# Two groups of heads share one bank of values in an unmasked attention kernel

## The edit

Value strips are 18 columns per head and tile of keys. A group with an even number has its values and its ones in columns 0 to 8, one with an odd number in 9 to 17, and the other half is zero. The products of two groups accumulate in one bank; its copy, its transposes and its division run once for the two. The masked attention keeps its strips.

```diff
         KW = KEY_W if special else SEQ
-        VALS = FIXED_VALS if special else TPB * HG * VC
+        VALS, CW = (FIXED_VALS, VC) if special else (TPB * HG * 2 * VC, 2 * VC)
         xn = ph.sb("xn", [P, 2, TPB, D], F32)
...
             else:
-                dve.memset(strips[:], 1.0).then_inc(setup, 1)
+                dve.memset(strips[:], 0.0).then_inc(setup, 1)
+                dve.wait_ge(setup, 1)
+                for u in range(2):
+                    for g in range(G):
+                        one = VC * (g % 2) + HD
+                        dve.memset(strips[:, u, g].rearrange("p (t j c) -> p t j c", t=TPB, j=HG)
+                                   [:, :, :, one:one + 1], 1.0)
...
                     for z, g in enumerate(groups):
-                        last = dve.tensor_tensor(strips[0:rows, u, g, 0:tiles * HG * VC]
-                                                 .rearrange("p (t j c) -> p t j c", t=tiles, j=HG)[:, :, :, 0:HD],
+                        first = 0 if special else VC * (g % 2)
+                        last = dve.tensor_tensor(strips[0:rows, u, g, 0:tiles * HG * CW]
+                                                 .rearrange("p (t j c) -> p t j c", t=tiles, j=HG)
+                                                 [:, :, :, first:first + HD],
                                                  product[:, z],
...
         ks = [ph.sb(f"ks{v}", [P, PAIRS, SEQ], BF16) for v in range(NBUF)]
-        vs = [ph.sb(f"vs{v}", [P, TPB, HG, VC], F32) for v in range(NBUF)]
+        vs = [ph.sb(f"vs{v}", [P, TPB, HG, 2 * VC], F32) for v in range(NBUF)]
         neg_max = ph.sb("neg_max", [P, NBUF, 2, PAIRS, TPB], F32)
...
         ctx_sb = ph.sb("ctx_sb", [P, SEQ], F32)
-        den = ph.sb("den", [P, 2, TPB, HG], F32)
+        den = ph.sb("den", [P, 2, TPB, HG, 2], F32)
         p_max = ph.ps("p_max", [P, 2, 2, SEQ])
...
+        def closes(k, c):
+
+            return c % 2 == 0 and inside(k, c, -1)
+
+        def pair(k, c):
+            return 2 * k + c // 2 - 1
+
         def inside(k, c, m):
...
             def normalise(k, c):
-                n, v, use = at(k, c, -1)
+                n, (_, v, use) = pair(k, c), at(k, c, -1)
                 turned = p_max[:, slot(c, TURN), 0].rearrange("p (t j w) -> p t j w", t=TPB, j=HG)
                 dve.wait_ge(ctx_turned, n + 1)
-                dve.tensor_scalar(den[:, 0], turned[:, :, :, HD], EPS_DEN, None, ALU.max).then_inc(norm_step, 1)
+                dve.tensor_scalar(den[:, 0], turned[:, :, :, HD:2 * VC:VC], EPS_DEN, None, ALU.max)\
+                   .then_inc(norm_step, 1)
                 dve.wait_ge(norm_step, 2 * n + 1)
...
                 dve.wait_ge(norm_step, 2 * n + 2)
-                dst = ctx_out[:].rearrange("p (b t) c -> p b t c", t=TPB)[:, use, :, v * HG * HD:(v + 1) * HG * HD]
-                dve.tensor_tensor(dst.rearrange("p t (j d) -> p t j d", j=HG), turned[:, :, :, 0:HD],
-                                  den[:, 1].rearrange("p t (j o) -> p t j o", o=1)
-                                  .to_broadcast([P, TPB, HG, HD]), ALU.mult).then_inc(normalised, 1)
+                for z in range(2):
+                    group = v - 1 + z
+                    dst = ctx_out[:].rearrange("p (b t) c -> p b t c", t=TPB)[:, use, :,
+                                                                               group * HG * HD:(group + 1) * HG * HD]
+                    last = dve.tensor_tensor(dst.rearrange("p t (j d) -> p t j d", j=HG),
+                                             turned[:, :, :, VC * z:VC * z + HD],
+                                             den[:, 1, :, :, z:z + 1].to_broadcast([P, TPB, HG, HD]), ALU.mult)
+                last.then_inc(normalised, 1)
...
                 for m in range(MAXU):
-                    if m == TURN and inside(k, c, -1):
+                    if m == TURN and closes(k, c):
                         normalise(k, c)
...
             def copy_ctx(k, c):
-                n, _, _ = at(k, c, -1)
-                act.wait_ge(products, TPB * (n + 1))
-                wait(act, ctx_turned, n)
+                act.wait_ge(products, TPB * at(k, c)[0])
+                wait(act, ctx_turned, pair(k, c))
                 act.copy(ctx_sb[:], p_ctx[:]).then_inc(ctx_copied, 1)
...
                         act.activation(probs[:, e % NP, :], p_sc[:, bank(c, e), :], ACT.Exp).then_inc(exps, 1)
-                    if e == 4 and inside(k, c, -1):
+                    if e == 4 and closes(k, c):
                         copy_ctx(k, c)
...
                 if m == TURN + 1:
-                    if inside(k, c, -1):
-                        pe.wait_ge(normalised, at(k, c, -1)[0] + 1)
+                    if closes(k, c):
+                        pe.wait_ge(normalised, pair(k, c) + 1)
                     if inside(k, c, 1):
...
                 pe.wait_ge(exps, EXPS * n + HG * (kt + 1))
-                if kt == 0:
-                    wait(pe, ctx_copied, n)
+                first = kt == 0 and v % 2 == 0
+                if first:
+                    wait(pe, ctx_copied, (pair(k, c) + 1))
                 for j in range(HG):
-                    last = pe.matmul(p_ctx[VW * j:VW * j + VC, :], vs[v][:, kt, j, :],
-                                     probs[:, exp_place(kt, j) % NP, :], start=(kt == 0), stop=(kt == TPB - 1))
+                    last = pe.matmul(p_ctx[VW * j:VW * j + 2 * VC, :], vs[v][:, kt, j, :],
+                                     probs[:, exp_place(kt, j) % NP, :], start=first, stop=(kt == TPB - 1),
+                                     skip_group_check=True)
                 last.then_inc(products, 1)
...
                     pe.wait_ge(max_done, MAXU * NG)
-                    wait(pe, normalised, at(k, c, -1)[0])
+                    if closes(k, c):
+                        wait(pe, normalised, pair(k, c))
                 if inside(k, c, 1):
...
                                  identity_bf[:]).then_inc(rows_ready, 1)
-                if inside(k, c, -1):
-                    pe.wait_ge(ctx_copied, at(k, c, -1)[0] + 1)
+                if closes(k, c):
+                    pe.wait_ge(ctx_copied, pair(k, c) + 1)
                     for t in range(TPB):
...
                     nc.dram_tensor(f"v_strips{z}", [NG, P, values], F32, kind="Internal").ap())
-                   for z, (width, values) in enumerate([(SEQ, TPB * HG * VC), (KEY_W, FIXED_VALS)])]
+                   for z, (width, values) in enumerate([(SEQ, TPB * HG * 2 * VC), (KEY_W, FIXED_VALS)])]
```

## The program it belongs to

```python
qkv = x_n @ W_qkv + b_qkv                       # x_n: 16 x 512 x 128
scores = jnp.einsum('bhqd,bhkd->bhqk', q, k) * SCALE
scores = scores - jnp.max(scores, axis=-1, keepdims=True)
attn = jnp.exp(scores)
attn = attn / jnp.maximum(jnp.sum(attn, axis=-1, keepdims=True), 1e-12)
ctx = jnp.einsum('bhqk,bhkd->bhqd', attn, v)
```

## The kernel as it stood

| what | before |
|---|---|
| median of 3 runs | 2537.64 us (2536.07 to 2538.49) |
| the profiled execution | 2537.36 us |
| its span in the trace | 2535.6 us |
| TensorE, busy share of the span | 76% |
| VectorE | 65% |
| ScalarE | 50% |
| GpSimd | 20% |

### Its profile

How to read it: one execution, slowest core, us unless ns; L and a number is a source line. 1 busy time by engine, 2 the same in 40 slices (tenths; PEclk the granted TensorE clock), 3 DMA queues, 4 the chain that set the end, 5 groups by cost and what they waited for, 6 DMA issues and landing times. The chain is left out here.

```text
span 2535.6 us, 51754 instructions
## 1 busy us (share of the span) xinstructions
PE 1932.6 (76%) x15116; PEld 1017.1 (40%) x15116; DVE 1636.3 (65%) x3384; ACT 1273.4 (50%) x2501; POOL 502.6 (20%) x943
## 2 busy tenths in 40 slices
PE   2648888888888857499927579898988986639994
PEld 1402111111111136266615435555555554626662
DVE  5778888888888855644455465656566565664443
ACT  2637777777777742033314345555555544203331
POOL 1400000000000000466514400000000000035661
PEclk9969999999999995699968779999999999759997
DMA  6921111111111100411127811111111110041115
GB/s 181 298 62 45 40 43 40 42 40 42 41 42 41 32 0 1 80 43 42 42 80 232 252 50 56 53 53 55 52 54 53 55 51 10 0 74 40 43 42 148
DMA packets 158600, 168.09 MB, mean 66 GB/s; under 512 B 21759, under 2 KB 132095, under 8 KB 158510
## 3 DMA queue, kind: packets, MB, share of 16 engines
q1 hardware_dynamic: 149805, 148.96, 20.9%
q0 software_dynamic: 8704, 17.98, 2.8%
HBM read 89.38 MB, written 75.91 MB: 65 GB/s over the span
## 5 line engine op out<-in xcount | busy, mean ns | idle before, releaser
L898 DVE TENSOR_REDUCE Aa_neg_max<-Aa_p_max 128x2 f32<-128x1024 f32 x512 | 608.4, 1222 | 89.4 <-PE Aa_p_max L993 89.2
L966 ACT ACTIVATE Aa_probs<-Aa_p_sc 128x512 f32<-128x512 f32 x1024 | 558.8, 603 | 159.3 <-PE Aa_p_sc L1004 159.2
L623 ACT ACTIVATE Ba_probs<-Ba_p_sc 128x256 f32<-128x256 f32 (+3 forms) x512 | 217.6, 440 | 130.1 <-PE Ba_p_sc L687 116.6
L1016 PE MATMUL Aa_p_ctx<-Aa_probs,Aa_vs 128*9 128x512 f32 x2048 | 268.6, 596 | 11.3 <-ACT Aa_ctx_sb L957 11.1
L1004 PE MATMUL Aa_p_sc<-Aa_qs,Aa_ks 51*128 51x512 bf16 x1024 | 199.0, 385 | 102.3 <-ACT Aa_probs L966 102.3
L993 PE MATMUL Aa_p_max<-Aa_ks,Aa_qs 48*128 48x512 bf16 x1024 | 201.5, 391 | 61.1 <-DVE Aa_neg_max L898 34.2
L541 DVE TENSOR_REDUCE Ba_neg_max<-Ba_p_max 128x1 f32<-128x128 f32 (+3 forms) x512 | 217.7, 484 | 40.0 <-PE Ba_p_max L660 39.9
L535 DVE TENSOR_REDUCE Ba_neg_max<-Ba_p_max 110x3 f32<-110x399 f32 (+1 forms) x256 | 128.7, 503 | 175.3 <-PE Ba_p_max L651 175.3
L659 PE MATMUL Ba_p_max<-Ba_ks,Ba_qs 108*128 108x128 bf16 (+3 forms) x512 | 139.3, 312 | 58.8 <-DVE Ba_neg_max L541 33.1
L993 PEld LDWEIGHTS Aa_p_max<-Aa_ks,Aa_qs 48*128 48x128 bf16 x1024 | 49.8, 94 | 324.2 <-issue 142.3
L617 ACT ACTIVATE Ba_probs<-Ba_p_sc 110x512 f32<-110x512 f32 (+1 forms) x160 | 95.3, 597 | 160.8 <-PE Ba_p_sc L679 129.8
(11 more groups left out here) (356 smaller groups left out, 3708.2 us busy)
## 6 DMA issues: line engine op xcount, KB each, us to landing
Aa_ks<-k_rows SPq DMA_DIRECT2D x128, 96.0 KB
v_strips<-Bp_strips SPq DMA_DIRECT2D x16, 616.0 KB, 5.4
k_rows<-Bp_parts SPq DMA_DIRECT2D x16, 436.5 KB, 3.6
Ba_ks<-k_rows SPq DMA_DIRECT2D x32, 218.2 KB
q_rows<-Ap_parts SPq DMA_DIRECT2D x16, 384.0 KB, 2.6
k_rows<-Ap_parts SPq DMA_DIRECT2D x16, 384.0 KB, 2.7
Aa_qs<-q_rows SPq DMA_DIRECT2D x128, 48.0 KB
q_rows<-Bp_parts SPq DMA_DIRECT2D x16, 384.0 KB, 2.7
```

Of the source, the lines that this page charges most:

```text
L623: act.activation(probs[:, prob(v, s), first:SEQ], p_sc[:, bank(v, s), first:SEQ], ACT.Exp)\
L898: dve.tensor_reduce(neg_max[:, v, :, m // TPB, m % TPB], p_max[:, slot(c, m + (m >= TURN))], AX.X, ALU.max, negate=True).then_inc(max_done, 1)
L966: act.activation(probs[:, e % NP, :], p_sc[:, bank(c, e), :], ACT.Exp).then_inc(exps, 1)
L1016: last = pe.matmul(p_ctx[VW * j:VW * j + VC, :], vs[v][:, kt, j, :], probs[:, exp_place(kt, j) % NP, :], start=(kt == 0), stop=(kt == TPB ...
```

## Measured

Change in run time: -0.33%.

The median is 2529.51 us (2526.26 to 2538.44) against 2537.42 us before, 20 runs each: ratio 0.9967, with a 95% interval from 0.9958 to 0.9977, so by the ratio 8.4 us faster (5.8 to 10.7; the medians differ by 7.9). The profiled execution of the changed kernel took 2533.53 us, 4 us more than its median; its span is 2531.7 us.

What follows compares the result with a forecast made beforehand. The prediction took DMA engines as the projection's limit and reductions' cadence and waits as setting attention rounds; 12 + 1.5 - 16.6 + 1, about -2 us, gave 2536 us, range 2522 to 2549.

Steps and rivals of the forecast that it cites:

- no clear change as the likeliest case: Whole kernel: the two sides nearly cancel, about -2 us; chances same 0.37, faster 0.33, slower 0.30.
- net gain of the attention loop: Attention: 16.6 us saved over 32 rounds, less 1 us that stays for the longer division.
- The price of the wide strips: Projection and setup: 4.72 MB more stored, taken as 12 us, and larger and extra memsets ahead of the loop, 1.5 us.
- all of it lies on the path: Projection: 15.3 us of added stores at 308 GB/s all lengthen the kernel, taken as 12 us for larger packets.
- The gain of a round that closes no pair: Attention, every second of 64 rounds: losing copy, transposes and division saves 0.52 us, times 32 rounds 16.6 us.
- The copy of the bank: Attention, rounds that close no pair: the copy's 0.16 us goes.
- The turn: Attention, rounds that close no pair: about half of 0.71 us goes, 0.36 us, as the transpose of the maxima stays.
- The longer division of a pair: Attention, VectorE: about 0.4 us longer, nearly all absorbed by about 0.3 us of waiting per pair; 1 us in total stays.
- The wider weight load: Attention's 256 value products: strongest way to slower, 4 ns per load, 8 us if nothing overlaps; 2547 us with full DMA.

Runs made afterwards that it cites:

- second comparison: The changed kernel again, without any edit, beside the kernel before on one chip: 2534.60 us (2526.0 to 2544.4, 12 runs), ratio 0.9984.

## Looking back

### Why the prediction was nearly right

The forecast was 2536 us, within 2522 to 2549, with no clear change as the likeliest case; it came to 2529.5 us, inside the range and on the faster side, by 8.4 us (5.8 to 10.7) in 20 runs of each kernel and by 4.1 us (0.3 to 7.9) in a second comparison. That the sum came so near is partly luck: its price was 5.1 us too high (13.5 forecast, 8.4 measured), its net gain of the attention loop 4.2 us too high (15.6 forecast, 11.4 measured), and about 5 of the 8.4 us lie in stages that the forecast left out.

The main cause is the attention loop, where one round works on one group of heads, and every second round closes a pair with the copy, the transposes (the turn) and the division. Two rounds take 22.78 us instead of 23.22, which is 14.0 us over 32 pairs; the first 12 rounds don't give their 2.6 us of it, and the wider strips ahead of the loop take 8.4 us back. By the profiles the end of the attention comes 3.1 to 3.3 us earlier.

**The price of the wide strips, forecast as 12 us of DMA and 1.5 us of setup: right in kind, and too high.** Setup costs 1.7 us (the first normalised tile starts at 44.7 instead of 43.0 us). The stage behind it, up to the first reduction of the attention, costs 6.7 us. A packet of 576 bytes took 29 ns by the median and one of 1,152 bytes takes 52: 23 ns times 8,192 packets over 16 engines is 11.8 us, close to the 12 that I took. The step that failed is that all of it lies on the path: the engines had a share of 0.94 in the window that I read, and 0.83 to 0.98 in others, and the larger stores raise it to 1.01. With the wide strips alone, and nothing of the gain, the first reduction starts 8.4 us later and the kernel is 11 us slower (7 to 15).

The Trainium skill's page "DMA: Bandwidth & Descriptors" (Why small descriptors are slow) states a fixed overhead of a few cycles for each packet. The trace agrees in kind: 576 bytes more cost 23 ns, so by an estimate from these two sizes about 6 of the 29 ns of the smaller packet go with no byte.

**The gain of a round that closes no pair, forecast as 0.52 us: 0.38 measured.** The copy of the bank was sized as 0.16 us and gave 0.23: the stretch of reductions that holds it went from 2.84 to 2.61 us. Put back alone into these rounds it costs 0.15 us, because the first products of the odd group wait for it; the other 0.08 us is that in the kernel before the products started later behind the copy, as told below. The turn was sized as 0.36 us and gave 0.15: from the reduction ahead of it to the second one behind went from 3.39 to 3.24 us. The four transposes, put back alone, cost all of that, 0.16 us: they delay the scores, these the exponentials, and these the next scores. The division of one group, put back alone, costs these rounds nothing: the second reduction behind it starts 3.24 us after the one ahead, with and without it, as it waits for TensorE. So the mis-sized term is the turn. I had halved a stretch that holds the transposes and 0.8 us of division on VectorE, and the division was not what held the round.

**The longer division of a pair, forecast as absorbed: right.** In the rounds that close a pair the reduction behind it starts 0.32 us later and the next one follows 0.31 us sooner. These rounds are even 0.06 us shorter by the mean (11.53 for 11.59), with the first products starting 0.05 us behind the end of the copy instead of 0.14. The traces show where this step comes from. With 0.14 us, TensorE's queue holds an instruction of its own, 51 ns long, that only waits for the copy, and the first weight load stands behind it; with 0.05 us, the first weight load carries the wait itself. That holds for every copy of the steady rounds in all eight traces, and in the kernel with the copy put back both forms stand side by side. The separate instruction came back with the copy, the division, or transposes and division put back, and not with the transposes alone; where it came back, the rounds that close a pair take 11.62 us. So 0.09 us of each such round, 2.9 of the loop's 14.0 us, come from how the built program holds that wait and not from the work left out. Why the build takes the one form or the other, the runs don't show.

**The wider weight load, feared as 8 us: no cost seen.** The load takes 96 ns instead of 88, twice the 4 ns more that I had estimated, but the block of eight products still takes 1.05 us. The Trainium skill's page "TensorE: Matmul & The Clock Gate" (LDWEIGHTS) says that a load goes with its columns, 1/1.2 ns for each; an estimate by it is 7.5 ns for 9 columns more, and the trace's 8 ns agree. From 9 to 128 columns the trace doesn't: it has 53 ns more (88 to 141), where an estimate by that page of the Trainium skill is 99 ns, and the measurement decides.

**What the forecast left out.** The first 12 rounds of the attention save nothing (135.5 us for 135.4), where six pairs at the steady rate would save 2.6 us. They begin with TensorE's clock granted at 0.50, that is 1.2 GHz, which it fell to while TensorE stood idle between the projection and the attention; in the changed kernel it was back at 2.4 GHz 30 us after the first matmul, before it was 25. No run changed the clock alone, but the eight traces go with it. Against 12 rounds at each kernel's own steady rate, the first 12 are 3.9 us shorter where TensorE ran at 1.2 GHz for 25.0 us from its first matmul of the maxima on, 3.1 shorter with 26.3, 1.2 to 2.0 shorter with 30.4 to 30.6, equal with 35.7, and 1.1 to 1.4 longer with 39.2 to 39.5. What sets the length of that stretch stays open.

**What stays open.** The profiles account for 3.1 to 3.3 us up to the end of the attention, the first comparison for 8.4. The rest lies in the stages behind, of which the change touches nothing: they took 1627.2 us before, and 1626.6 and 1621.1 us in two executions of the changed kernel; in five other kernels with the same stages, 1624.4 to 1629.6 us. Most of this spread is in the projection for the masked attention, which took 117.2 to 123.1 us in the eight traces, with TensorE's granted clock at 0.86 in the two shortest and 0.82 in the two longest. In the second comparison, executions of like granted clock lie 9 us apart (2527.6 against 2536.9 us at the higher clock), close to the 8.4 us of the first, and the smaller difference of the whole comes from a larger share of executions at the lower clock (7 of 12 against 5 of 23). That speaks against chance, but the grouping was made afterwards, and how the change should act on a later stage, the runs don't show.

### What to carry to other kernels

Price work that leaves a pipelined loop by the wait that it ends, not by its length: here 0.8 us of division cost its own round nothing and 0.6 us of transposes cost theirs 0.16 us, since TensorE's fixed order handed their delay on through scores and exponentials. Compare how the built programs wait, too, also where the source is the same: here a wait in an instruction of its own cost 0.09 us a round. Bytes added to a stage that is bound by DMA cost what the engines can't take up in the idle share that they still have, so read that share over the whole stage. And where a change sums up two terms of opposite sign, compare the traces stage by stage: the later stages alone varied by 8 us between executions.

### What the runs showed of the hardware

- The same program stage, untouched by any edit, took 1621.1 to 1629.6 us in eight executions; two executions of one kernel differed by 5.4 us there and by 0.2 us up to there, the other way.
- A packet between SBUF and memory took 29 ns with 576 bytes, 47 ns with 1,024 and 52 ns with 1,152, by the median.
- The first products behind the copy that they wait for started 0.05 us after the copy's end where the first weight load carried the wait, and 0.14 us after it where a separate instruction of TensorE's queue (51 ns) did, in all steady rounds of eight traces and within one execution.
- The first 12 rounds of the attention took 135.4 us where TensorE's clock was at 1.2 GHz for 25.0 us from its first matmul there on, and 139.3 us where it was for 39.2 us (in the kernel with transposes and division put back, whose steady rounds are 0.19 us shorter per pair than before).
